# One binary convolution block, banded attention and a two-expert mixture on eight cores: another order for the same attention and feed-forward steps

### What is the reference?

```python
# x: (32, 128, 28, 28) f32
def conv_block(x):
    out = conv3x3(binarize(x), binarize(w1))
    out = clip(batchnorm_train(out, gamma1, beta1), -1.0, 1.0)
    out = conv3x3(binarize(out), binarize(w2)) + x
    return clip(batchnorm_train(out, gamma2, beta2), -1.0, 1.0)

def attn(x):                       # x = layer norm of the 784 tokens of an image
    q, k = x @ Wt, x @ Wx          # 32 units each
    h = tanh(q[:, :, None, :] + k[:, None, :, :] + bh)
    e = (h @ Wa)[..., 0] + ba      # only in a band of 32 keys round each query
    return softmax(e - 10000.0 * (1.0 - band), axis=-1) @ x

def moe(tokens):                   # tokens = layer norm again
    probs = softmax(tokens @ router_w.T, axis=-1)
    rw, re = top_k(probs, 2)
    rw = rw / rw.sum(-1, keepdims=True)
    combine = zeros((N, 8)).at[arange(N)[:, None], re].set(rw)
    out = tokens
    for e in range(8):
        y = gelu(tokens @ w1[e] + b1[e]) @ w2[e] + b2[e]
        out = out + combine[:, e:e + 1] * y
    return out

t = to_tokens(conv_block(x))
t = t + attn(layer_norm(t))
t = t + moe(layer_norm(t))
```

### What was edited?

The list `ORDER` is replaced by another list of the same steps. No step is added, removed or changed, and the constants beside the list stay as they are. The core of the diff, the beginning and the end of both lists (the middle, where chains interleave, is left out):

```diff
@@ ORDER @@
-    turn_windows 0 0, turn_windows 0 1, scale_w1 0 0, batch_norm 0 0, high_w1 0 0, clip 0 0, batch_norm 0 1,
-    turn_windows 0 2, turn_windows 0 3, batch_norm 0 2, clip 0 1, clip 0 2, clip 0 3, window_sum 0 0, queries 0
-    0, batch_norm 0 3, keys 0 0, clip 1 0, window_var 0 0, batch_norm 1 0, square_windows 0 0, square_windows 0
-    1, square_windows 0 2, square_windows 0 3, window_sum 0 1, window_rstd 0 0, turn_windows 1 0, window_var 0
-    1, spread_rstd 0 0, window_sum 0 2, turn_windows 1 1, turn_windows 1 2, turn_windows 1 3, window_var 0 2,
-    batch_norm 1 1, window_rstd 0 1, batch_norm 1 2, normalise 0 0, window_sum 0 3, batch_norm 1 3, window_var 0
-    3, normalise 0 1, normalise 0 2, keep_rstd 0 0, put_queries 0 0, score 0 0, clip 1 1, square_windows 1 0,
-    clip 1 2, normalise 0 3, square_windows 1 1, square_windows 1 2, window_rstd 0 2, square_windows 1 3, clip 1
-    3, scale_queries 0 0, scale_keys 0 0, window_rstd 0 3, add 0 0, add 0 1, add 0 2, queries 1 0, low_w1 0 0,
-    score 0 1, score 0 2, score 0 3, score 0 4, score 0 5, score 0 6, score 0 7, add 0 3, window_sum 1 0,
-    turn_scores 0 0, add 0 4, add 0 5, tanh 0 0, tanh 0 1, tanh 0 2, window_var 1 0, tanh 0 3, tanh 0 4, keys 1
-    0, spread_rstd 1 0, keep_warm 0 0, tanh 0 5, turn_probs 0 0, add 0 6, keep_warm 0 1, window_sum 1 1,
-    window_var 1 1, add 0 7, window_rstd 1 0, weigh_values 0 0, tanh 0 6, tanh 0 7, keep_scores 0 0, scale_w2 0
-    0, exp 0 0, exp 0 1, window_sum 1 2, exp 0 2, turn_t1 0 0, window_rstd 1 1, window_rstd 1 2, window_rstd 1
-    3, window_var 1 2, window_sum 1 3, score 1 0, window_var 1 3, normalise 1 0, normalise 1 1, normalise 1 2,
-    keep_rstd 1 0, put_queries 1 0, normalise 1 3, keep_probs 0 0, tanh 1 0, tanh 1 1, band 0 0, band 0 1, band
-    0 2, band 0 3, square_t1 0 0, tanh 1 2, tanh 1 3, band_max 0 0, band_max 0 1, band_max 0 2, exp 0 3,
-    band_max 0 3, subtract_max 0 0, subtract_max 0 1, subtract_max 0 2, score 1 1, score 1 2, keep_probs 0 1,
-    sum 0 0, sum 0 1, turn_probs 0 1, inverse 0 0, subtract_max 0 3, divide 0 0, scale_queries 1 0, turn_x2 0 0,
-    inverse 0 1, scale_keys 1 0, widen 0 0, add 1 0, add 1 1, add 1 2, add_values 0 0, keep_x2 0 0, high_x2 0 0,
-    divide 0 1, logits 0 0, weigh_values 0 1, tanh 1 4, tanh 1 5, gate 0 0, square_t1 0 1, turn_t1 0 1, score 1
-    3, score 1 4, turn_weights 0 0, copy_weights 0 0, score 1 5, add 1 3, widen 0 1, t1_sum 0 0, up 0 0, t1_rstd
-    0 0, t1_var 0 0, tanh 1 6, add 1 4, add 1 5, t1_normalise 0 0, add 1 6, keep_weights 0 0, residual 0 0, best
-    0 0, low_x2 0 0, up 0 1, best_hits 0 0, score 1 6, turn_x2 0 1, tanh 1 7, best_order 0 0, first_best 0 0,
-    best_one 0 0, keep_x2 0 1, mask_best 0 0, second 0 0, high_x2 0 1, score 1 7, turn_probs 0 2, add_values 0
-    1, second_hits 0 0, sum 0 2, logits 0 1, second_order 0 0, weigh_values 0 2, gap 0 0, first_second 0 0,
-    turn_scores 1 0, inverse 0 2, second_one 0 0, both 0 0, difference 0 0, keep_probs 0 2, keep_scores 1 0,
-    gelu 0 0, gelu 0 1, turn_t1 0 2, up 0 2, tilt 0 0, up 0 3, up 0 4, up 0 5, gate 0 1, sum 0 3, turn_weights 0
-    1, square_t1 0 2, weights 0 0, round_weights 0 0, gelu 0 2, gelu 0 3, t1_sum 0 1, copy_weights 0 1, up 0 6,
-    up 0 7, rest_weights 0 0, down 0 0, t1_var 0 1, add 1 7, t1_normalise 0 1, inverse 0 3, divide 0 2, gelu 0
...
-    both 1 3, difference 1 3, tilt 1 3, gate 1 3, weights 1 3, down 6 4, copy_weights 1 3, up 7 2, up 7 3,
-    round_weights 1 3, rest_weights 1 3, weigh 5 6, weigh 5 7, weigh 6 0, high_x2 1 3, weigh 6 1, finish 5 0,
-    down 6 5, down 6 6, keep_weights 1 3, weigh 6 2, gelu 6 3, gelu 6 4, t1_rstd 1 2, down 6 7, weigh 6 3, weigh
-    6 4, up 7 4, up 7 5, down 7 0, down 7 1, down 7 2, down 7 3, gelu 6 5, gelu 6 6, low_x2 1 3, gelu 6 7, gelu
-    7 0, gelu 7 1, widen 1 3, gelu 7 2, gelu 7 3, weigh 6 5, weigh 6 6, weigh 6 7, gelu 7 4, weigh 7 0, finish 6
-    0, gelu 7 5, weigh 7 1, weigh 7 2, weigh 7 3, weigh 7 4, up 7 6, up 7 7, down 7 4, down 7 5, down 7 6,
-    residual 1 3, weigh 7 5, weigh 7 6, gelu 7 6, weigh 7 7, t1_rstd 1 3, gelu 7 7, down 7 7, finish 7 0
+    turn_windows 0 0, turn_windows 0 1, scale_w2 0 0, window_rstd 0 0, batch_norm 0 0, scale_w1 0 0, clip 0 0,
+    batch_norm 0 1, batch_norm 0 2, turn_windows 0 2, turn_windows 0 3, clip 0 1, clip 0 2, batch_norm 0 3,
+    batch_norm 1 0, square_windows 0 0, window_rstd 0 1, window_rstd 0 2, batch_norm 1 1, queries 0 0,
+    square_windows 0 1, window_rstd 0 3, window_rstd 1 0, turn_windows 1 0, square_windows 0 2, keys 0 0,
+    spread_rstd 0 0, high_w1 0 0, turn_windows 1 1, turn_windows 1 2, turn_windows 1 3, square_windows 0 3,
+    batch_norm 1 2, square_windows 1 0, clip 0 3, clip 1 0, score 0 0, window_sum 0 0, window_var 0 0, clip 1 1,
+    batch_norm 1 3, keep_rstd 0 0, put_queries 0 0, square_windows 1 1, square_windows 1 2, score 0 1, score 0
+    2, square_windows 1 3, window_sum 0 1, window_sum 0 2, score 0 3, score 0 4, tanh 0 0, tanh 0 1, tanh 0 2,
+    window_var 0 1, window_var 0 2, normalise 0 0, window_sum 0 3, normalise 0 1, window_var 0 3, tanh 0 3, tanh
+    0 4, tanh 0 5, tanh 0 6, normalise 0 2, normalise 0 3, window_sum 1 0, score 0 5, clip 1 2, clip 1 3,
+    scale_queries 0 0, scale_keys 0 0, window_var 1 0, tanh 0 7, queries 1 0, keep_scores 0 0, keep_rstd 1 0,
+    add 0 0, add 0 1, add 0 2, window_sum 1 1, add 0 3, window_var 1 1, add 0 4, add 0 5, window_sum 1 2, score
+    0 6, score 0 7, add 0 6, add 0 7, turn_scores 0 0, window_sum 1 3, window_var 1 2, window_var 1 3, exp 0 0,
+    exp 0 1, put_queries 1 0, keep_probs 0 0, tanh 1 0, tanh 1 1, keys 1 0, normalise 1 0, exp 0 2, square_t1 0
+    0, tanh 1 2, spread_rstd 1 0, tanh 1 3, normalise 1 1, normalise 1 2, normalise 1 3, window_rstd 1 1, band 0
+    0, band 0 1, band 0 2, band 0 3, keep_probs 0 1, keep_warm 0 0, band_max 0 0, band_max 0 1, turn_probs 0 0,
+    band_max 0 2, band_max 0 3, window_rstd 1 2, subtract_max 0 0, subtract_max 0 1, window_rstd 1 3,
+    subtract_max 0 2, subtract_max 0 3, keep_warm 0 1, weigh_values 0 0, sum 0 0, sum 0 1, inverse 0 0, exp 0 3,
+    scale_queries 1 0, divide 0 0, keep_x2 0 0, high_x2 0 0, scale_keys 1 0, inverse 0 1, low_w1 0 0, add 1 0,
+    turn_t1 0 0, divide 0 1, add 1 1, add_values 0 0, widen 0 0, widen 0 1, add 1 2, add 1 3, score 1 0, tanh 1
+    4, tanh 1 5, tanh 1 6, t1_rstd 0 0, tanh 1 7, score 1 1, score 1 2, sum 0 2, turn_probs 0 1, gate 0 0,
+    t1_sum 0 0, t1_var 0 0, turn_x2 0 0, logits 0 0, score 1 3, add 1 4, square_t1 0 1, weigh_values 0 1,
+    t1_normalise 0 0, add 1 5, add 1 6, low_x2 0 0, t1_rstd 0 1, score 1 4, best 0 0, copy_weights 0 0,
+    best_hits 0 0, residual 0 0, best_order 0 0, inverse 0 2, first_best 0 0, sum 0 3, best_one 0 0, inverse 0
+    3, turn_t1 0 1, up 0 0, up 0 1, mask_best 0 0, add 1 7, widen 0 2, keep_weights 0 0, second 0 0, add_values
+    0 1, second_hits 0 0, keep_scores 1 0, second_order 0 0, keep_x2 0 1, gap 0 0, first_second 0 0, high_x2 0
+    1, turn_weights 0 0, keep_probs 0 2, second_one 0 0, gelu 0 0, divide 0 2, both 0 0, difference 0 0, tilt 0
+    0, weights 0 0, score 1 5, score 1 6, round_weights 0 0, score 1 7, turn_x2 0 1, turn_probs 0 2,
+    rest_weights 0 0, t1_sum 0 1, gelu 0 1, gelu 0 2, logits 0 1, t1_var 0 1, t1_normalise 0 1, divide 0 3,
+    low_x2 0 1, turn_scores 1 0, residual 0 1, best 0 1, weigh_values 0 2, gate 0 1, square_t1 0 2, copy_weights
+    0 1, best_hits 0 1, up 0 2, best_order 0 1, turn_t1 0 2, first_best 0 1, best_one 0 1, gelu 0 3, gelu 0 4,
...
+    low_x2 1 3, gelu 6 1, gate 1 3, gelu 6 2, gelu 6 3, weigh 5 6, weigh 5 7, weigh 6 0, weigh 6 1, finish 5 0,
+    copy_weights 1 3, weigh 6 2, weigh 6 3, weigh 6 4, down 6 7, up 7 5, weigh 6 5, weigh 6 6, weigh 6 7, weigh
+    7 0, finish 6 0, up 7 6, keep_weights 1 3, gelu 6 4, gelu 6 5, down 7 0, down 7 1, gelu 6 6, down 7 2, up 7
+    7, weigh 7 1, weigh 7 2, weigh 7 3, weigh 7 4, weigh 7 5, gelu 6 7, gelu 7 0, gelu 7 1, down 7 3, down 7 4,
+    gelu 7 2, gelu 7 3, gelu 7 4, gelu 7 5, weigh 7 6, weigh 7 7, residual 1 3, gelu 7 6, down 7 5, down 7 6,
+    gelu 7 7, down 7 7, finish 7 0
```

### What does the profiler show before the change?

The page is one execution under the profiler, slowest core; times in us unless marked ns, Lnnn a source line. Parts: engine busy times, 40 slices in busy tenths (PEclk is TensorE's granted clock), DMA queues, the critical chain, the costliest instruction groups (busy, mean ns, idle before and its releaser), DMA issues.

```text
span 300.7 us, 4959 instructions; the slowest of 8 cores (298.1 to 300.7 us)
## 1 busy us (share of the span) xinstructions
PE 272.0 (90%) x1653; PEld 160.0 (53%) x1653; DVE 241.8 (80%) x573; ACT 202.0 (67%) x371; POOL 53.4 (18%) x70
## 2 busy tenths in 40 slices
PE   5499999998999999879666976999999999999995
PEld 2255555564555555446411545366666766665553
DVE  1469999998899999679998988579997777878652
ACT  1158999890689999996885386687856454745441
POOL 8200000005000000015653542401131032010000
PEclk9599999999999999999895796699999999999999
DMA  6999998000000000000000000064133606075530
GB/s 153 315 322 324 324 323 254 4 2 0 0 2 2 0 2 0 0 2 2 3 0 0 2 0 0 4 215 140 77 103 142 229 15 240 4 243 228 150 135 27
DMA packets 10633, 30.00 MB, mean 100 GB/s; under 512 B 2056, under 2 KB 5232, under 8 KB 9584
## 3 DMA queue, kind: packets, MB, share of 16 engines
q1 hardware_dynamic: 10608, 29.68, 30.0%
HBM read 27.98 MB, written 1.71 MB: 99 GB/s over the span
## 4 chain that ended last, share of the span: by engine, by line
PE 70%; DVE 14%; ACT 5%; issue 5%; DMA 3%; POOL 1%; SPq 0%; DVEq 0%; ACTq 0%; POOLq 0%
PE psX L1482 15%; PE psA L1292 9%; PE psF L1292 6%; PE psW L1292 6%; PE psX L1292 6%; DVE arena L499 4%; DMA arena<-in_x_dram 3%; PE psA L1426 3%; PE psW L1433 3%; PE psF L1391 2%; ACT arena L710 2%; PE psA L1265 2%; PE psW L1444 2%; PE psA L1467 2%; PE psX L1467 2%
## 5 line engine op out<-in xcount | busy, mean ns | idle before, releaser
L1482 PE MATMUL psX<-arena,w2f 128*128 128x392 f32 x128 | 48.8, 501 | 0.0
L710 ACT ACTIVATE arena<-arena 128x784 bf16<-128x784 f32 (+1 forms) x52 | 44.1, 848 | 0.4
L1246 DVE TENSOR_TENSOR arena<-arena 128x392 f32<-128x392 f32 x64 | 34.0, 567 | 6.3 <-DMA arena<-token_weights 2.7
L1292 PE MATMUL psA<-arena 128*128 128x392 f16 x144 | 27.2, 345 | 5.7 <-DVE arena L911 5.7
L869 ACT ACTIVATE arena<-psA,rwT 128x392 f32<-128x392 f32 x32 | 18.6, 583 | 15.9 <-PE psA L1469 15.9
L1482 PEld LDWEIGHTS psX<-arena,w2f 128*128 128x128 f32 x128 | 22.4, 190 | 11.0 <-issue 0.9
L706 ACT ACTIVATE arena<-arena 128x784 f16<-128x784 f32 (+1 forms) x34 | 27.5, 810 | 0.4
L813 ACT ACTIVATE arena<-arena,bh 128x1568 f32<-128x1568 f32 x16 | 24.9, 1596 | 2.7 <-DVE arena L499 1.7
L1292 PE MATMUL psX<-arena 128*128 128x392 f16 x144 | 25.8, 332 | 0.1
L1292 PE MATMUL psW<-arena 128*128 128x392 f16 x144 | 25.8, 332 | 0.0
L1292 PE MATMUL psF<-arena 128*128 128x392 f16 x144 | 25.8, 332 | 0.0
(11 more groups left out here) (212 smaller groups left out, 568.6 us busy)
## 6 DMA issues: line engine op xcount, KB each, us to landing
arena<-in_x_dram SPq DMA_DIRECT2D x16, 784.0 KB, 18.8
arena<-token_weights SPq DMA_DIRECT2D x8, 1568.0 KB, 7.9
out_dram<-arena SPq DMA_DIRECT2D x8, 196.0 KB, 7.7
arena<-in_L_conv_w_dram SPq DMA_DIRECT2D x2, 576.0 KB, 13.5
w1f<-in_L_ffn_w_dram SPq DMA_DIRECT2D x1, 512.0 KB, 17.1
w2f<-in_L_ffn_w_dram SPq DMA_DIRECT2D x1, 512.0 KB, 16.1
token_weights<-arena SPq DMA_DIRECT2D x8, 12.2 KB
bh<-in_L_attn_bh_dram SPq DMA_DIRECT2D x4, 0.1 KB
```

Source lines behind the costliest of these rows:

```text
L710: return a_.activation(squares, v, ACT.Square, accum_out=sums[:, 1, n:n + 1])
L1246: v_.tensor_tensor(weighed[:, v % WEIGHED_RING, :], hidden[:, v % HIDDEN_RING, :], spread[:, b % SPREAD_RING, j * HALF:(j + 1) * HALF], AL ...
L1292: ins = mm(dst[:, b, 0:HALF], cw[:, c, k * P:(k + 1) * P], pad[:, b * ROWS + k // 3:b * ROWS + k // 3 + ROWS, k % 3:k % 3 + SIDE], start=( ...
L1482: mm(acc[:, 0:HALF], w2f[:, j, :], weighed[:, v % WEIGHED_RING, :], start=False, stop=(j == EXPERTS - 1)).then_inc(s_down, 1)
```

### How long did it take before?

| | us |
|---|---|
| time, median of 3 runs | 302.08 (301.79 to 302.69) |
| profiled execution, its own time | 302.53 |
| its span, slowest core | 300.7 |
| spans of the eight cores | 298.1 to 300.7 |
| TensorE (PE) busy in the span | 272.0 (90%) |
| VectorE (DVE) busy | 241.8 (80%) |
| ScalarE (ACT) busy | 202.0 (67%) |
| GpSimd (POOL) busy | 53.4 (18%) |
| mean granted TensorE clock of the eight cores | 0.949 to 0.960 |

### What happened to the run time?

The edit saved 1.7% of the run time.

| | before | new order |
|---|---|---|
| time, median of 4 runs, us | 302.23 | 297.25 |
| ratio (95% interval) | | 0.983 (0.981 to 0.985) |
| span of the slowest core, us | 300.7 (core 2) | 295.4 (core 1) |
| spans of the eight cores, us | 298.1 to 300.7 | 292.4 to 295.4 |
| mean granted clock, eight cores | 0.949 to 0.960 | 0.964 to 0.981 |

The kernel became 1.7% faster, about 5.0 us, outside the predicted range. (The ratio leaves out one new run of 306.77 us, whose die ran slower; the other three lie between 296.67 and 297.36.)

The account below looks back on a forecast made before the run. TensorE was taken to bound the last hundred microseconds, so only an earlier dense stretch could pay: -1.3 (first batch) - 1.0 (expert products) + 0.5 (late chain) + 0.5 (end) = -1.3 us, giving 300.8 us, range 298.6 to 302.7.

Parts of the forecast that it names:

- The held variance: First attention batch, VectorE: variance takes 2.90 us beside GpSimd's addition; moving later variances helps copy scores about 1.3 us earlier.
- The clock: TensorE, 160 to 165 us: 3.16 us busy out of 5 at 0.50, named as room, without its own term.
- a hold-up in this stretch: First batch: some gain held up again, as keeping the second batch's norms stands ahead of the first exponential; unsized.
- The two expert products put ahead of the turned weights: Second batch: about 1.0 us of TensorE work goes into time that was idle.
- a later second chain: Second batch: the new order makes the second chain come late, costing 0.5 us.
- The half clock that the prediction named as room from 185 to 190 us: TensorE, 185 to 190 us: 4.34 us busy out of 5 at 0.50, within the stretch where the price is read.
- The end: Behind the last gelu: fewer products stand there, which may lose 0.3 to 0.7 us; 0.5 in the sum.
- The strongest way to the other side: Second image's variance still takes 2.9 us under GpSimd's addition, second chain late: 303.3 us; slower by over 0.3%: chance 0.18.

### Why was the prediction wrong?

The prediction had the sign and the place right and the size wrong: 1.3 us forecast, about 5.0 us measured (302.23 to 297.25). By parts, on the slowest cores: up to the first weighed values of the first batch 1.3 us were forecast and 3.95 measured, from there to the first weighed hidden rows 0.5 and 1.03, and at the end a loss of 0.5 against a gain of 0.23.

**The main cause.** Most of the gain was made in the first attention batch, and two positions in the list are enough for it. With only these two moved in the old order (a tiny window variance issued before instead of during GpSimd's addition, and the second batch's queries placed between scores 5 and 6 instead of behind score 0) the kernel took 298.26 us, a ratio of 0.985 (0.981 to 0.989) to the kernel before, where the new order has 0.983 (0.981 to 0.985). The variance alone gave 299.87 us (ratio 0.990), the queries alone 301.70 us (0.996), against 302.44 us for the kernel before on the same chip. The new order does not owe all of its gain to these two: in the mean of the eight cores it is ahead by 4.0 us at the first weighed values, less than the 4.8 us of the two moves because its additions begin later, and gains another 1.6 us behind them, where the two moves lose 0.4.

**The held variance: right.** The prediction said that a variance of four elements a row, which took 2.90 us beside GpSimd's addition, held up the additions and the tanhs, and that the new order frees them. On all eight cores of the kernel before it ended within 0.05 us of GpSimd's addition, after 2.3 to 2.9 us; moved ahead of that addition it took 0.17 us; and when a variance of the new order was put under the addition, it took 2.30 us and the kernel's ratio rose from 0.983 to 0.987, with intervals that only touch. By the Trainium skill, page "SBUF — State Buffer", section "SBUF: two separate sides", VectorE in a two-port mode and GpSimd share a pair of ports that one of them holds for a whole instruction; this trace agrees, with 0.17 us against 2.90 us for the same four elements. The eighth tanh ended at 160.26 instead of 161.61 us, 1.35 us earlier, close to the 1.3 us of the forecast, although the additions began 0.98 us later (forecast: 1.1). Part of that agreement is luck, as the prediction named the move of the queries but had no price for what their old place cost: behind score 0 they took 1.56 us at half clock and held up the score that GpSimd's addition waits for. That addition began 7.62 us behind the first addition in the kernel before, 7.03 with the queries alone moved, and 7.02 in the new order.

**The clock: the step that failed.** The prediction named TensorE's half clock from 160 to 165 us as room, and then priced the first batch by VectorE and ScalarE alone; it had no term for the clock coming back, and gave no reason for leaving it out. That was the missing part. In the kernel before TensorE idled between the late scores, 1.23 us ahead of the last one, and the granted clock was 0.50 (1.2 GHz) from 160 to 165 us: the last score took 1.53 us, the turned scores 1.10, the second batch's keys 1.59 and its spread norms 1.59. In the new order the scores follow more closely, with the queries' 0.84 us among them, the granted clock from 155 to 170 us was 1.00 (2.4 GHz), and the same steps took 0.86, 0.65, 0.89 and 0.88 us: about 2.5 us less. So the scores were copied 2.02 us earlier instead of 1.3 (1.35 from the tanh, 0.67 from the last score), and another 1.93 us were gained from there to the first weighed values. The way there leads through TensorE: behind the norms stand filler matmuls in both lists (3.96 us before, 3.49 in the new order), and only behind these the turned probabilities. In the kernel before GpSimd had finished the probabilities at 169.50 us, but TensorE turned them from 171.53 on; in the new order they were finished at 167.47 and turned from 167.53 on. The prediction had instead booked a hold-up in this stretch, because the copy of the second batch's norms stands ahead of the first exponential. At the full clock the norms were there at 164.03 us, and the exponential began 3.20 us behind the copied scores, before 3.58. With the queries alone put back in the new order the clock fell on two cores, and there the exponential began 4.8 us behind them: the hold-up comes with the half clock. The Trainium skill, page "TensorE: Matmul & The Clock Gate", section "What's actually happening", says that the throttled state is the default and activity releases it; this trace agrees, with 0.50 before and 1.00 after for the same matmuls.

Both moves act on the clock. From the copied scores to the first filler matmul a core took 2.7 us at the full clock and 4.0 to 4.5 us where the clock fell. It was the long time on 8 of 8 cores in the kernel before, on 5 with the queries alone moved, on 2 with the variance alone, on none with both or in the new order, and on 2 again when in the new order the queries alone were put back, or a variance alone was put under GpSimd's addition. Each count is of one execution. Which gap exactly makes the clock fall stays open.

**The two expert products put ahead of the turned weights: in line with what was measured, not shown.** Forecast: 1.0 us gained, 0.5 lost by a later second chain. From the first weighed values to the first weighed hidden rows the slowest cores gained 1.03 us, all counted. With the two products put back the ratio was 0.986 instead of 0.983 (0.26%, intervals that overlap), and the eight cores' mean for that stretch went from 27.7 back to 29.1 us, 29.0 in the kernel before. The second chain takes 0.73 us longer from its weighed values to its turned result (3.39 us instead of 2.66), inside that sum. The half clock that the prediction named as room from 185 to 190 us stayed with its work: in the new order, where that work lies about 4 us earlier, 0.50 was granted from 180 to 185 us.

**The end: wrong, small.** A loss of 0.3 to 0.7 us was expected, as fewer products were thought to stand behind the last gelu. The lists say otherwise: behind the last `up` five `down` follow on TensorE in the new order (10 matmuls, 3.46 us) and four in the kernel before (8 matmuls, 2.80 us). There was no loss: the last gelu ended at 289.82 us while TensorE was busy without a gap until the last product, and from the first weighed hidden rows to the last step of VectorE the two kernels took the same time within 0.23 us.

**The strongest way to the other side** was that the variance of the second batch's second image would still meet GpSimd's addition. It missed it by 1.03 us (151.56 against 152.59) and took 0.16 us. Behind addition 4, one place later, it does meet it.

### What carries over to other kernels?

When a stretch has TensorE at half its clock and a change closes the gaps ahead of it, price the matmuls of that stretch at both clocks: here the missing term, about 2.5 us, was larger than the whole forecast. Ask too which queue the next steps stand in: filler work kept TensorE from a result that was ready. Look for small instructions with a far too long duration (maximum against median of one line), and see which other engine's instruction ends with them; moving one such step by a single place on its engine was worth 1.0% of this kernel. And on many cores count on how many of them the clock falls, as the slowest sets the time: with the variance alone moved, the eight cores were 3.8 us ahead in the mean, and the kernel became 2.6 us faster.

### What did the runs show of the hardware that was not expected?

The hold behind GpSimd's addition is not a matter of the size of VectorE's step: a step of four elements was held, and larger ones of other forms were not. VectorE's additions, with one input in PSUM, kept to 1.88 to 2.02 us, and the sums over 512 elements to 0.68 us, beside the same GpSimd addition that held the variance. A multiplication with both inputs in SBUF was slowed beside another step of GpSimd, and ended 0.15 us behind it: the new order's timeline has

```profile
188.11 1.30 POOL L673 TENSOR_TENSOR arena<-arena,band 112x512 f32<-112x512 f32 x1
...
188.79 0.77 DVE L1147 TENSOR_TENSOR arena<-arena 112x128 f32<-112x128 f32 x1
```

where the same multiplication alone took 0.28 us. And the clock can fall from one step of a core to the next: with the queries alone moved, the last score took 0.86 us, the turned scores 1.5 us later 1.06 instead of 0.65, and the keys behind them 1.59 instead of 0.89 us.
